# Runs of eight edges in a sort by blocks, with its tables laid out by block on the partitions

## What was changed

RUN goes from 4 to 8, so RUN_COLS goes from 17 to 9 and SLOT_COLS from 68 to 72. A unit of 256 edges holds 32 runs instead of 64. MAX_UNITS goes from 1,090 to 1,114, the tiles from 2,180 to 2,228, the groups of units from 137 to 140, and the sorted edges are loaded to the partitions in four copies of 32 rows, not two of 64. The tables of blocks and groups, on every partition before, lie with the block on the partition; prefixes, ranks and starts come from four small matmuls. A run's place in its group, three passes over 17 x 50 elements on VectorE before, is made by a sign on ScalarE (1,152 columns) and nine matmuls of three columns a group ahead, and VectorE sums three numbers per run. The numbering of the output pieces moves from the tables to group 2 of the units; some buffers are shared. The set-up on GpSimd makes the constants for it. The diff, cut:

```diff
 SORT_TILES = 64
 SG = ECOLS // SORT_TILES
+PLACE_AT = 256
 STEP = 32
 LINE = 4
 LINES = STEP // LINE
-RUN = 4
-RUN_BITS = 2
+RUN = 8
+RUN_BITS = 3
 FIELDS = 2
 CODE_LOW, CODE_SIGN = 1 << 10, 15
 CODE_HALF = M // 2
 assert CODE_LOW + CODE_HALF < 0x7C00
 RUN_COLS = -(-((P * SORT_TILES + NB * (RUN - 1)) // RUN) // P)
 SLOT_COLS = RUN_COLS * RUN
+RUN_MID = RUN_COLS * P // 2
+assert RUN_MID <= 2048
...
-UNIT_RUN_BITS = 6
+UNIT_RUN_BITS = 5
...
-                n = PLACES * RUN * FIELDS // 8
-                for k in range(8):
+                n = PLACES * RUN * FIELDS // 16
+                for k in range(16):
                     pool.dma_start(edge_d.rearrange("(p n) e -> p (n e)", p=RUN_ROWS)[:, k * n:(k + 1) * n], zeros_h[0:RUN_ROWS, 0:n].bitcast(F16)).then_inc(s["pads_written"], 16)
-                pool.wait_ge(s["pads_written"], 8 * 16)
+                pool.wait_ge(s["pads_written"], 16 * 16)
...
-                n = NB * SG // 4
-                for k in range(4):
-                    mm = pe.matmul(A[:, k, 0:n], ones[0:TWIN, :], flat_count[0:TWIN, k * n:(k + 1) * n], start=True, stop=True)
-                mm.then_inc(s["prefix_ready"], 1)
+                pe.matmul(A[:, 0, 0:SG], tri[:], runs_t[0:TWIN, :], start=True, stop=True).then_inc(s["prefix_ready"], 1)
+                pe.wait_ge(s["keys_ready"], 1)
+                pe.matmul(A[:, 1, 0:2 * NB], ones[0:NB, :], diag[:, 0:2, :].rearrange("p k b -> p (k b)"), start=True, stop=True).then_inc(s["rows_keyed"], 1)
+                pe.wait_ge(s["starts_ready"], 1)
+                pe.matmul(A[:, 2, 0:3 * NB], ones[0:NB, :], diag[:].rearrange("p k b -> p (k b)"), start=True, stop=True).then_inc(s["rows_placed"], 1)
+                pe.wait_ge(s["shift_ready"], 1)
+                pe.matmul(A[0:TWIN, 3, 0:SG], dif[:], shift_t[0:TWIN, :], start=True, stop=True).then_inc(s["delta_made"], 1)
...
+                def places(g, k):
+
+                    pe.wait_ge(s["steps_ready"], g + 1)
+                    for c in range(RUN_COLS):
+                        mm = pe.matmul(C[:, k, PLACE_AT + c * 3:PLACE_AT + (c + 1) * 3], stepped[0:BLKS + 1, c * P:(c + 1) * P],
+                                       delta_h[0:BLKS + 1, bass.ds(g, 1), :].rearrange("p k v -> p (k v)"), start=True, stop=True)
+                    mm.then_inc(s["places_ready"], 1)
+
+                def sort_step(g, k, j, part=None, ahead=True):
 
                     if part != 1:
-                        if j == 0 and not (isinstance(g, int) and g < 2):
-                            pe.wait_ge(s["group_out"], g - 1)
+                        if j == 0 and not (isinstance(g, int) and g < 1):
+                            pe.wait_ge(s["group_out"], g)
+                        if j == 0 and ahead:
+                            places(g + 1, 1 - k)
                         pe.wait_ge(s["spread_steps"], (g * 2 + j + 1) * FIELDS)
...
+                def steps_of(g):
+
+                    if not (isinstance(g, int) and g == 0):
+                        act.wait_ge(s["places_ready"], g)
+                    act.activation(stepped[0:BLKS + 1, :], run_row[0:BLKS + 1, :], ACT.Sign, bias=bias_t[0:BLKS + 1, bass.ds(g, 1)]).then_inc(s["steps_ready"], 1)
...
+                L(dve.tensor_scalar(runs_i[:], group_tot[:], float(RUN - 1), None, ALU.add))
+                L(dve.tensor_scalar(runs_i[:], runs_i[:], RUN_BITS, None, ALU.arith_shift_right))
+                dve.tensor_copy(runs_t[:], runs_i[:]).then_inc(s["counted"], 1)
...
+                L(dve.tensor_tensor_scan(thru_t[:], runs_t[:], zeros_h[:, 0:SG], 0.0, ALU.add, ALU.add))
+                units, key, start, end, rank = (key_t[:, k:k + 1] for k in range(5))
+                L(dve.tensor_scalar(units_t[:], thru_t[:, SG - 1:SG], float(RUN_ROWS - 1), None, ALU.add))
+                L(dve.tensor_scalar(units_t[:], units_t[:], UNIT_RUN_BITS, None, ALU.arith_shift_right))
+                L(dve.tensor_copy(units, units_t[:]))
+                L(dve.scalar_tensor_tensor(out=key, in0=units, scalar=float(TWIN), in1=blk_no[:], op0=ALU.mult, op1=ALU.add))
+                for n, v in enumerate((key, units)):
+                    L(dve.tensor_scalar(diag[:, n, :], fold[0:NB, 0:NB], v[0:NB], None, ALU.mult))
+                dve.engine_nop().then_inc(s["keys_ready"], 1)
...
-                L(dve.tensor_scalar(banks(runs_i), A[:, :, 0:n], float(RUN - 1), None, ALU.add))
-                L(dve.tensor_scalar(runs_i, runs_i, RUN_BITS, None, ALU.arith_shift_right))
-                L(dve.tensor_copy(flat_runs, runs_i))
-                L(dve.tensor_tensor_scan(flat_before, flat_runs, zeros_h[:], 0.0, ALU.add, ALU.add))
-                L(dve.tensor_tensor(flat_before, flat_before, flat_runs, ALU.subtract))
-
-                L(dve.tensor_reduce(start_b[:], runs, AX.X, ALU.add))
...
-                L(dve.tensor_tensor(smaller, across(end_b[:], NB), down(end_b[:], NB), ALU.is_lt))
-                L(dve.tensor_reduce(rank_b[:], smaller, AX.X, ALU.add))
-                L(dve.tensor_tensor(smaller, smaller, across(units_b[:], NB), ALU.mult))
-                L(dve.tensor_reduce(start_b[:], smaller, AX.X, ALU.add))
-                L(dve.tensor_tensor(end_b[:], start_b[:], units_b[:], ALU.add))
-
-                L(dve.tensor_tensor(smaller, across(rank_b[:], NB), down(lane[:, 0:NB], NB), ALU.is_equal))
-                L(dve.tensor_tensor(smaller, smaller, across(lane[:, 0:NB], NB), ALU.mult))
-                L(dve.tensor_reduce(order_b[:], smaller, AX.X, ALU.add))
...
-                L(dve.tensor_tensor_scan(local[:].rearrange("p g b -> p (g b)"), keep[:].rearrange("p g b -> p (g b)"),
-                                         runs_g.rearrange("p g b -> p (g b)"), 0.0, ALU.mult, ALU.add))
-                L(dve.tensor_tensor(local[:], local[:], runs_g, ALU.subtract))
-                L(dve.tensor_tensor(shift_g, shift_g, local[:], ALU.subtract))
-                L(dve.tensor_copy(delta[:, :, 0:1], shift_g[:, :, 0:1]))
-                L(dve.tensor_tensor(delta[:, :, 1:BLKS], shift_g[:, :, 1:BLKS], shift_g[:, :, 0:NB], ALU.subtract))
-
-                mine = runs_g[:, :, 0:NB]
-                L(dve.tensor_tensor(mine, local[:, :, 0:NB], fold[:, 0:NB].rearrange("p (k b) -> p k b", k=1).broadcast_to([P, SG, NB]), ALU.mult))
-                L(dve.tensor_reduce(group_base[:], mine, AX.X, ALU.add))
...
+                L(dve.tensor_tensor(shift_t[:], thru_t[:], runs_t[:], ALU.subtract))
+                L(dve.tensor_tensor(shift_t[:], shift_t[:], junk_t[:], ALU.add))
+                L(dve.tensor_scalar(shift_t[:], shift_t[:], start, None, ALU.add))
+                dve.tensor_tensor(shift_t[:], shift_t[:], local, ALU.subtract).then_inc(s["shift_ready"], 1)
...
+                L(dve.tensor_copy(delta_h[:, :, 0], A[0:TWIN, 3, 0:SG]))
+                L(dve.tensor_tensor(delta_f[:, 0], A[0:TWIN, 3, 0:SG], delta_h[:, :, 0], ALU.subtract))
+                L(dve.tensor_copy(delta_h[:, :, 1], delta_f[:, 0]))
+                L(dve.tensor_tensor(delta_f[:, 1], delta_f[:, 0], delta_h[:, :, 1], ALU.subtract))
+                dve.tensor_copy(delta_h[:, :, 2], delta_f[:, 1]).then_inc(s["delta_ready"], 1)
...
+                def take_places(i, k):
+
+                    dve.wait_ge(s["places_ready"], i * 2 + k + 1)
+                    L(dve.tensor_reduce(place[:], C[:, k, PLACE_AT:PLACE_AT + 3 * RUN_COLS].rearrange("p (c v) -> p c v", v=3), AX.X, ALU.add))
+
                 def group_places(i, k):
 
-                    here = bass.ds(i * 2 + k, 1)
-                    L(dve.tensor_tensor(reached[:], local[:, here, :].broadcast_to([P, RUN_COLS, BLKS]),
-                                        run_no[:].rearrange("p (c k) -> p c k", k=1).broadcast_to([P, RUN_COLS, BLKS]), ALU.is_le))
-                    L(dve.tensor_tensor(reached[:], reached[:], delta[:, here, :].broadcast_to([P, RUN_COLS, BLKS]), ALU.mult))
-                    L(dve.tensor_reduce(place[:], reached[:], AX.X, ALU.add))
-                    L(dve.tensor_tensor(place_i[:], place[:], run_no[:], ALU.add))
+                    L(dve.scalar_tensor_tensor(out=place_i[:], in0=place[:], scalar=0.5, in1=run_no[:], op0=ALU.mult, op1=ALU.add))
...
-            raw = lo_hot[:].rearrange("p b t l -> p (b t l)").bitcast(F16)[:, 0:PLACES * RUN * FIELDS]
-            RAW_WORDS = PLACES * RUN * FIELDS // 2
+            raw = hots[:].bitcast(F16)[:, 0:PLACES * RUN * FIELDS]
...
+                    if g == 2:
+                        number_pieces()
```

More of the change, by code:

```diff
@@ L260, in build @@
             zeros_h = tb("zeros_h", [P, SG * NB], BF16)
-            keep = tb("keep", [P, SG, BLKS], BF16)
+            tri = tb("tri", [TWIN, P])
+            dif = tb("dif", [TWIN, TWIN])
+            run_row = tb("run_row", [TWIN, RUN_COLS * P], F16)
+            stepped = tb("stepped", [TWIN, RUN_COLS * P], BF16)
+            delta_h = tb("delta_h", [TWIN, SG, 3], BF16)
+            delta_f = tb("delta_f", [TWIN, 2, SG])
+            blk_no = tb("blk_no", [P, 1])
```

(139 more changed lines are left out.)

46 lines of the change are left out of this document (7 added, 39 removed).

## The computation

```python
src = concatenate([edge_index[0], loops]); dst = concatenate([edge_index[1], loops])
e = leaky_relu(a_src[src] + a_dst[dst], 0.2)
ee = exp(e - segment_max(e, dst)[dst])
alpha = ee / (segment_sum(ee, dst)[dst] + 1e-16)
agg = segment_sum(h[src] * alpha[:, :, None], dst)      # 16 values per node
scores = layernorm(agg + b_gat).reshape(B, N, 4, 4).mean(heads)
top-2 of the 4 experts, softmax of their scores, out += gate * expert(x)
```

## Baseline

| | before |
|---|---|
| median (3 runs) | 4160.18 us (4157.43 to 4185.01) |
| the profiled execution: own time / span | 4170.91 / 4169.2 us |
| busy: TensorE / VectorE / ScalarE / GpSimd | 2785.7 / 2803.7 / 1968.9 / 2784.5 us |
| edge scatters (L493) | 544, 674.2 us busy, 471.5 to 1314.4 us |
| edge gathers (L1228) | 2,180, 1344.1 to 4083.4 us |
| last chain | GpSimd 49%, issue 16%, every other engine 1% or less |

### Its profile

The page is one execution under the profiler, slowest core; times in us unless marked ns, Lnnn a source line. Parts: engine busy times, 40 slices in busy tenths (PEclk is TensorE's granted clock), DMA queues, the critical chain, the costliest instruction groups (busy, mean ns, idle before and its releaser), DMA issues.

```text
span 4169.2 us, 59836 instructions
## 1 busy us (share of the span) xinstructions
PE 2785.7 (67%) x19158; PEld 2168.6 (52%) x19194; DVE 2803.7 (67%) x4674; ACT 1968.9 (47%) x3257; POOL 2784.5 (67%) x2785
## 2 busy tenths in 40 slices
PE   5488433368885288777777677777677676677685
PEld 1255322245653276555556565556556565555563
DVE  8877999988885367555665656565666565565664
ACT  0011000001110478666766677666667676666773
POOL 3000388878875777777777777777777777777771
PEclk8799655568886579788888888888878888788887
DMA  1133211169998922222222222222222222222293
GB/s 54 31 93 94 64 45 45 45 70 122 120 116 116 115 46 57 51 51 51 56 51 46 52 54 56 51 51 51 49 43 55 51 56 51 51 51 46 51 46 26
DMA packets 383251, 253.27 MB, mean 61 GB/s; under 512 B 302146, under 2 KB 337538, under 8 KB 382596
## 3 DMA queue, kind: packets, MB, share of 16 engines
q1 hardware_dynamic: 295284, 220.70, 25.4%
q0 software_dynamic: 87552, 29.20, 9.7%
q10 hardware_dynamic: 144, 0.00, 0.0%
HBM read 179.40 MB, written 70.24 MB: 60 GB/s over the span
## 4 chain that ended last, share of the span: by engine, by line
POOL 49%; issue 16%; DVE 1%; PE 1%; DMA 1%; ACT 0%; DVEq 0%; SPq 0%; ACTq 0%; POOLq 0%
POOL gath L1228 49%; DMA gath<-tab_d,src_no 0%; DMA blk_row<-blk_d 0%; PE A L1400 0%; PE C L1377 0%; PE A L1408 0%; PE A L1390 0%; ACT nodes L1292 0%; PE C L1360 0%; DVE A L1623 0%; DVE nodes L1624 0%; DVE spread L1538 0%; DVE spread L1456 0%; DVE spread L1459 0%; DVE acc L1551 0%
## 5 line engine op out<-in xcount | busy, mean ns | idle before, releaser
L1228 POOL DMA_INDIRECT gath<-tab_d,src_no x2116 | 2003.1, 947 | 644.7 <-issue 644.7
L1377 PE MATMUL C<-spread,lo_hot 128*128 128x160 f32 x4360 | 850.6, 361 | 589.0 <-DVEq L1553 377.2
L1377 PEld LDWEIGHTS C<-spread,lo_hot 128*128 128x128 f32 x4360 | 779.2, 236 | 720.6 <-DVEq L1553 488.0
L493 POOL DMA_INDIRECT edge_d<-run_slots,slots x544 | 674.2, 1239 | 602.3 <-ACT run_slots L692 439.2
L1258 ACT ACTIVATE lo_gap<-lane,lo_less 128x128 bf16<-128x128 f32 x2192 | 667.5, 388 | 4.4
L1551 DVE TENSOR_TENSOR acc<-acc,C 128x160 f32 x1090 | 349.7, 321 | 378.8 <-PE C L1377 162.1
L1360 PEld LDWEIGHTS C<-damp,lo_hot_t 128*128 128x128 f32 x4384 | 534.4, 198 | 114.0 <-issue 114.0
L1360 PE MATMUL C<-damp,lo_hot_t 128*128 x4384 | 544.4, 280 | 53.8 <-ACT lo_hot_t L1249 36.8
L605 PE MATMUL C<-wide_rec,hot_lo 128*128 128x136 f16 x2048 | 271.9, 305 | 300.3 <-DVE wide_rec L893 300.3
L605 PEld LDWEIGHTS C<-wide_rec,hot_lo 128*128 128x128 f16 x2048 | 242.2, 123 | 352.9 <-DVE wide_rec L893 294.3
L1538 DVE TENSOR_TENSOR spread<-hi_hot,C 128x2560 f32<-128x2560 f32 x137 | 386.4, 2821 | 4.7
(11 more groups left out here) (284 smaller groups left out, 3435.8 us busy)
## 6 DMA issues: line engine op xcount, KB each, us to landing
lo_rows<-lo_d SPq DMA_DIRECT2D x137, 512.0 KB
gath<-tab_d,src_no POOLq DMA_INDIRECT x2116
pixels<-in_x SPq DMA_DIRECT2D x32, 392.0 KB, 6.4
src<-in_x SPq DMA_DIRECT2D x32, 392.0 KB, 9.3
nodes<-t_d SPq DMA_DIRECT2D x98, 128.0 KB, 2.8
nodes<-x_d SPq DMA_DIRECT2D x98, 128.0 KB, 2.9
out<-nodes SPq DMA_DIRECT2D x784, 16.0 KB
edge_d<-run_slots,slots POOLq DMA_INDIRECT x544
```

Of the source, the lines that this page charges most:

```text
L493: pool.indirect_dma_start(edge_d, bass.IndirectOffsetOnAxis(ap=slots[:, k, c:c + 1], axis=0), run_slots[:, k, c * RUN:(c + 1) * RUN, :].re ...
L1228: pool.indirect_dma_start(gath[:, g % BUFS, j, :], None, node_d if g < BUFS else tab_d, bass.IndirectOffsetOnAxis(ap=src_no[:, t:t + 1], a ...
L1377: mm = pe.matmul(C[:, bank, at:at + HI * VALS], lo_hot[:, g % UNROLL, u * U + j, :], spread[:, u * U + j].rearrange("p h v -> p (h v)"), s ...
```

## A guess before measuring

Four stretches, each with its own limit, such as VectorE in the first sort loop and tables and GpSimd's gathers: -45 - 43 + 0 + 60 + 12 = about -16 us, so 4144 us, with 4105 to 4178 holding 8 times in 10.

## Measured

Change in run time: -0.34%.

| | before | after |
|---|---|---|
| median (20 runs each) | 4160.09 us | 4150.14 us |
| ratio, 95% interval | | 0.9966 (0.9955 to 0.9977) |
| the profiled execution's span | 4169.2 us | 4155.4 us |
| edge scatters | 544 | 288 |
| edge gathers | 2,180 | 2,228 |

The change makes the kernel 10 us faster by the medians and 13.8 us by the two profiled spans. The spans can be cut at events that both kernels have, so that every microsecond of the 13.8 has a place (each column is one execution). The table cuts at the clearing of the rank sums (`pos`), the quantising's first reduction in the first sort loop, the additions that follow each convolution, the first and the last gather.

The account below looks back on a forecast made before the run.

Parts of the forecast that it names:

- 17 times 2.8 us: First sort loop: VectorE passes about 2.8 us shorter in each of 17 groups, entered as -45 us.
- The gathers: Edge stage: padding raises tiles from 2,180 to 2,228, one gather per 1.251 us on GpSimd, +60 us, all on the path.
- The tables: Tables before the first image, on VectorE alone: passes worth 19 + 35 us go, 11 us come in, -43 us.
- estimate of 11 us for what comes in: Tables: about 35 small operations and waits for four matmuls come in, 11 us.
- The first sort loop: 17 groups beside the quantising: VectorE is the limit, fewer scatters would not matter, shorter passes give -45 us.
- 26.2 us a group: First sort loop: eight groups take the 210 us stretch, with VectorE busy for nearly all of it.
- The second sort loop: 15 groups: saved passes become a wait for the convolution, 0 to -0.3 us an image, given back by matmuls and width: 0.
- The load of the sorted edges: After the sort: four copies, not two, twice the bytes, +10 us, and +2 for four conversions in place of two.
- The strongest way to the other side: Second loop: ScalarE's sign forces table loads before square roots, 23 us; tables save only 20; gathers win, 4190 us; no chance given.

## Review

### Why the forecast time held, and which step of it was wrong

The prediction was 4144 us, 16 below; measured were 4150, 10 below, ratio 0.9966 (0.9955 to 0.9977). The main cause of the small gain is that two halves of the change work against each other. The new tables and places with runs of 4 kept took 4102.7 us where the kernel before took 4164.7 on the same chip, 62 us less. Runs of 8 alone, with the old tables, took 4222.6, 58 us more. The two do not simply add, because the first sort loop needs both: there they save 52.9 us together, against 9.3 and 25.2 alone.

That the total came so near is in part luck: tables and first loop gave 13 us more than forecast, and the second loop, the load and stretches that the forecast left out took more than that back. The forecast's own 17 times 2.8 us is also 48, not the 45 that it added up.

**The gathers: right.** Forecast were 48 more tiles at one gather per 1.251 us, 60 us, all on the path. First to last gather went from 2739.3 to 2799.7 us. With the units cut back to 1,090 in the changed kernel, which leaves out the room for the worst case, they took 2742.8, and the kernel 4087.0 us.

**The tables: right, a little low.** Forecast -43 us, measured -48.5 (end of the tables at 142.7, then 94.2 us). The estimate of 11 us for what comes in was too high: the small operations mostly take 0.15 to 0.27 us each, about 9 us together, and VectorE shows no wait for the four matmuls, which run beside its other work, a scan of 4.42 us that is needed anyway among it.

**The first sort loop: size nearly right, one of two limits missed.** Forecast were -45 us from 2.8 us less of VectorE's passes in each of 17 groups; VectorE was taken for the only limit, and the fewer scatters were given no part. Measured were -52.9 us, 25.47 to 22.34 us a group, and this step is the one that failed: the passes alone do not give the gain. With the place passes gone but 17 scatters kept, a group took 24.94 us and VectorE waited 44.7 us for scatters; with 9 scatters but the old passes, 25.07 us; with both, at the old slot width, 22.04. In the kernel before, GpSimd had no free time in the loop either: 132 scatters were busy for 170.0 us of 210, and the other 40.2 lay in gaps of 0.3 us. That is 27.0 us for the 17 scatters of a group, against VectorE's 25.1 to 25.6 us, so GpSimd fell behind, and VectorE waited for it only in the last three groups (from 799 us on) and for 11.15 us after them. The forecast's 26.2 us a group, from eight groups in 210 us, was a miscount that hid this: in that stretch VectorE began one every 25.3 us. With the scatters out of the way VectorE's own term was sized well: 25.07 to 22.34 us is 2.73 a group, forecast 2.8. The 0.3 us between 22.04 and 22.34 is the width of 72 slots, not 68.

Nor is a scatter's cost fixed. Beside VectorE's 16-bit products, which read two tensors from SBUF, most took 1.13 to 1.90 us; while VectorE waited, 0.96. The Trainium skill's page SBUF — State Buffer, section Who interferes with whom, has such a product contend only with GpSimd instructions that read SBUF, and infers that descriptor generation isn't held by it; the scatters here are longer beside such products, so for them the measurement decides. Which part of a scatter is held no run shows.

**The second sort loop: the mechanism was right, the size a little off.** Forecast was that the saved passes would turn into a wait for the convolution, net 0. They did: VectorE waits 2.54 us there, where it had come just as the convolution ended. But an image went from 26.58 to 27.03 us, +6.7 in all, since the term for the runs of 8 was too small. With runs of 4 the new places gave 26.08 us, and 26.03 with 9 of the 17 scatters, so it isn't the number of scatters: the 72 slots, not 68, are what is left, in VectorE's one-hots and TensorE's sort matmuls, and cost 0.95 us an image, 14 us in 15. No run changed the width alone with the new places.

**The load of the sorted edges: right.** Forecast 12 us for twice the bytes and four conversions, measured 14.8: 11.1 in the wait for the loads, 2.75 in the first four conversions, where there were two.

**The rank stage: no cause.** +3.8 us where the code is the same. In seven profiles it took 294.3 to 313.0 us and went with the granted clock of the stretch (0.95 and 0.88 at these ends), and kernels with the new tables lie on both sides of the kernel before, so it isn't put down to the change.

**The sign on ScalarE.** The strongest way to the other side was a table load before each square root. No load appears in the second loop, and the sign of 1,152 columns takes 1.25 us in time that ScalarE had. The load itself takes 1.28 us in the trace; the Trainium skill's page ScalarE: Activation LUTs, section What ACT_TABLE_LOAD costs, has 1283 ns for it and a load for every switch to a different set, and the trace agrees with the 1283 ns.

### What to carry to other kernels

Before crediting a loop's gain to one engine, add busy time and issue gaps of every other engine in the same stretch: a second engine that fills the stretch is a limit of its own, and only removing both moves the period (0.4 and 0.5 us alone, 3.4 together). Count what each engine needs for one turn of the loop (27.0 us on GpSimd, 25.3 on VectorE here): with two buffers between them the slower one can lag for most of a short loop before a single wait names it. A coarser granule in one stage is paid where the padding is processed: 48 more gathers, wider one-hots and a doubled load cost more here than the fewer scatters gave. Where a change has two halves, run each alone; here the half that was kept for its 9 scatters lost 58 us by itself, and the other half alone (4102.7 us) beats the whole change by 47 us.

### What the runs showed of the hardware that was not expected

A DMA busy share at its top needs a look at the queues. In the second sort loop it is 0.97 with 17 scatters a group and 0.98 with 9 (the window view, 290 us each; the kernel before, then the same with 9 scatters), and the image period 26.58 and 26.51 us:

```profile
950.00:1240.00 290.00, 249.86 (x1631) 170.56 (x1630) 256.44 (x206) 33.46 (x42) 230.81 (x188) 0.82 0.97 118
```

```profile
940.00:1230.00 290.00, 250.94 (x1652) 173.28 (x1649) 256.91 (x207) 33.21 (x43) 115.19 (x97) 0.84 0.98 116
```

The scatters are not what fills it. In the kernel before, GpSimd's queue has 3.2% of it and the queue of the plain transfers 93.8% (950 to 1240 us; queue, kind: packets, MB, share of 16 engines):

```profile
q1 hardware_dynamic: 79806, 33.89, 93.8%
q0 software_dynamic: 6073, 0.40, 3.2%
```

No wait of VectorE or TensorE in these stretches names a DMA, so nothing here shows the DMA engines as the limit; but no run took the plain transfers away, so it isn't excluded either.

Where 8 of 17 scatters of a group were left out, the slots they would have filled kept the zeros written at the start, and the edge stage took longer: first to last gather 1.308 us each in place of 1.257, with 85.8 us behind the last one grown to 124.9. The gathers themselves kept their pace (0.944 us and a gap of 0.3). The time went into nine waits of GpSimd for the multiplication on VectorE that frees a buffer of gathered rows, 116.2 us together and 48.6 at most; the kernel before has no such wait:

```profile
POOL gath L1228 <- DVE C L1530: 116.2, 9, 48.6
```

GpSimd's queue from 1700 to 3900 us shows it too; here the kernel before, then the one with 9 scatters:

```profile
q0 software_dynamic: 56247, 21.71, 10.2%
```

```profile
q0 software_dynamic: 54235, 20.94, 44.9%
```

Fewer packets and bytes took four times the share. Many gathers of one and the same row would explain it, but no run here tests that.
